# Pair layer of a four-layer graph network: shifted engine orders, folded gate weights, marks by broadcast DMA

## The edit

In the pair layer the marks are no longer multiplied out by TensorE: two DMAs per group broadcast them to `mk` in SBUF, [128, 512] bf16, eight buffers, and both scans read that. `WF = W2 Wg` and `BF = b2 Wg + bg` are computed once, so that the gate matmul reads `hid` directly, and the ScalarE step that wrote `inter` is gone; the multiply adds the bias and reads `p_inter` from PSUM. `p_got` and `p_inter` have two PSUM banks. The steps stand in new orders with new lags, and the loop is unrolled by eight. The gather code is as before.

```diff
-        return self.base // slots if self.it is None else self.it * (UNROLL // slots) + self.base // slots
-def run_ticks(eng, a, b, steps):
+        return self.base // slots if self.it is None else self.it * (self.unroll // slots) + self.base // slots
+def run_ticks(eng, a, b, steps, settled=LAG + AHEAD, unroll=UNROLL):
...
 
     end = min(b, NG)
-    count = max(end - max(a, LAG + AHEAD), 0) // UNROLL
+    count = max(end - max(a, settled), 0) // unroll
...
-            for t in range(end - count * UNROLL, end - (count - 1) * UNROLL):
+            for t in range(end - count * unroll, end - (count - 1) * unroll):
...
-def edges_3(nc, sb, ps, sem, ix, marks, tabg, start, next_start, t2, ident, sel2, w2b, b2b, w2g, b2g):
+def edges_3(nc, sb, ps, sem, ix, marks, tabg, start, next_start, t2, ident, w2b, b2b, w2g, b2g):
+    MARKS, LAGS, ROUND = 8, 4, 8
     with Stage(nc) as c:
-        W2, WG = sb(c, "W2", [P, P]), sb(c, "WG", [P, P])
-        B2, BG = sb(c, "B2", [P, 1]), sb(c, "BG", [P, 1])
+        W2, WG, W2T, WF = (sb(c, n, [P, P]) for n in ("W2", "WG", "W2T", "WF"))
+        B2, BG, BF = (sb(c, n, [P, 1]) for n in ("B2", "BG", "BF"))
         first = [sb(c, f"first{i}", [P, C, 2, D]) for i in range(AHEAD)]
...
+        mk = [sb(c, f"mk{i}", [P, W], BF16) for i in range(MARKS)]
         got = [sb(c, f"got{i}", [P, C, 2, D]) for i in range(AHEAD)]
-        starts, own, pre, hid, inter, gate, gated, run = (
+        starts, own, pre, hid, gate, gated, run = (
+            [sb(c, f"{n}{i}", [P, W]) for i in range(2)] for n in ("starts", "own", "pre", "hid", "gate", "gated", "run"))
         rows = [sb(c, f"rows{i}", [P, 2, C, D]) for i in range(2)]
-        p_first, p_got, p_inter, p_gate, p_own, p_sum = (
-            ps(c, n, [P, C * P]) for n in ("p_first", "p_got", "p_inter", "p_gate", "p_own", "p_sum"))
+        p_first, p_gate = (ps(c, n, [P, C * P]) for n in ("p_first", "p_gate"))
+        p_got, p_inter = ([ps(c, f"{n}{i}", [P, C * P]) for i in range(2)] for n in ("p_got", "p_inter"))
         p_out = [ps(c, f"p_out{i}", [P, C, P]) for i in range(2)]
-        zeroed, weights_in = (sem(c, n) for n in ("zeroed", "weights_in"))
+        zeroed, weights_in, folds, folded = (sem(c, n) for n in ("zeroed", "weights_in", "folds", "folded"))
         first_in, got_in = ([sem(c, f"{n}{i}") for i in range(AHEAD)] for n in ("first_in", "got_in"))
+        mk_in = [sem(c, f"mk_in{i}") for i in range(MARKS)]
         stored = [sem(c, f"stored{i}") for i in range(2)]
...
+        def each(eng, *steps):
+            run_ticks(eng, 0, NG + 1 + max(lag for lag, _ in steps), steps, MARKS + LAGS, ROUND)
...
                 def load(g):
-                    s, row = g.slot(AHEAD), snapped(sp, g.row)
-                    wait_from(sp, remarked, g.n - AHEAD + 1)
+                    s, m, row = g.slot(AHEAD), g.slot(MARKS), snapped(sp, g.row)
+                    wait_from(sp, summed, g.n - MARKS + 1)
+                    for h in range(2):
+                        at = slice(h * D, (h + 1) * D)
+                        sp.dma_start(mk[m][at, 0:g.w], marks[1][h, 0:1, ds(row, g.w)].to_broadcast((D, g.w))).then_inc(mk_in[m], 16)
+                    wait_from(sp, turned_first, g.n - AHEAD + 1)
                     for h in range(2):
                         sp.dma_start(first[s][0:g.p, :, h, :], by_edge(start, h, row, g.w)).then_inc(first_in[s], 16)
-                    sp.dma_start(mk[s][:, 0:g.w], marks[1][:, 0, ds(row, g.w)]).then_inc(first_in[s], 16)
                     sp.dma_start(both_halves(next_start, row, g.w), zeros[0:g.p, :, :]).then_inc(blanked, 16)
 
-                each_group(sp, (0, load))
+                each(sp, (0, load))
...
                 pe.wait_ge(weights_in, 128)
+                nc.tensor.transpose(p_gate[:, 0:P], W2[:, :], ident[:, :]).then_inc(folds, 1)
+                pe.wait_ge(folded, 1)
+                nc.tensor.matmul(p_inter[0][:, 0:P], W2T[:, :], WG[:, :], start=True, stop=True)
+                nc.tensor.matmul(p_inter[1][:, 0:1], WG[:, :], B2[:, :], start=True, stop=True).then_inc(folds, 1)
+                pe.wait_ge(folded, 3)
+                def interact(g):
+                    s = g.slot(2)
+                    pe.wait_ge(relued, g.n + 1)
+                    wait_from(pe, products, g.n - 1)
+                    nc.tensor.matmul(p_inter[s][:, 0:g.w], W2[:, :], hid[s][:, 0:g.w], start=True, stop=True).then_inc(mixed, 1)
+                    wait_from(pe, gates, g.n)
+                    nc.tensor.matmul(p_gate[:, 0:g.w], WF[:, :], hid[s][:, 0:g.w], start=True, stop=True).then_inc(scored, 1)
 
...
-                def gate_scores(g):
-                    pe.wait_ge(biased, g.n + 1)
-                    wait_from(pe, gates, g.n)
-                    nc.tensor.matmul(p_gate[:, 0:g.w], WG[:, :], inter[g.slot(2)][:, 0:g.w], start=True, stop=True).then_inc(scored, 1)
                 def first_rows(g):
                     s = g.slot(AHEAD)
-                    pe.wait_ge(first_in[s], 48 * g.turn(AHEAD) + 48)
+                    pe.wait_ge(first_in[s], 32 * g.turn(AHEAD) + 32)
                     wait_from(pe, started, g.n)
                     turn_to_features(nc, p_first, first[s], g, ident).then_inc(turned_first, 1)
-                    wait_from(pe, owned, g.n)
-                    nc.tensor.matmul(p_own[:, 0:g.w], sel2[:, :], mk[s][:, 0:g.w], start=True, stop=True).then_inc(marked, 1)
 
                 def gathered_rows(g):
                     s = g.slot(AHEAD)
                     pe.wait_ge(got_in[s], 128 * g.turn(AHEAD) + 128)
-                    wait_from(pe, added, g.n)
-                    turn_to_features(nc, p_got, got[s], g, ident).then_inc(turned_got, 1)
-                def marks_again(g):
-                    wait_from(pe, summed, g.n)
-                    nc.tensor.matmul(p_sum[:, 0:g.w], sel2[:, :], mk[g.slot(AHEAD)][:, 0:g.w], start=True, stop=True).then_inc(remarked, 1)
-                def interact(g):
-                    pe.wait_ge(relued, g.n + 1)
-                    wait_from(pe, biased, g.n)
-                    nc.tensor.matmul(p_inter[:, 0:g.w], W2[:, :], hid[g.slot(2)][:, 0:g.w], start=True, stop=True).then_inc(mixed, 1)
-                each_group(pe, (3, turn_back), (2, gate_scores), (0, first_rows), (2, marks_again), (1, gathered_rows), (1, interact))
+                    wait_from(pe, added, g.n - 1)
+                    turn_to_features(nc, p_got[g.slot(2)], got[s], g, ident).then_inc(turned_got, 1)
+                each(pe, (2, interact), (4, turn_back), (0, first_rows), (1, gathered_rows))
...
                 def gates_of(g):
+                    s = g.slot(2)
                     act.wait_ge(scored, g.n + 1)
                     wait_from(act, products, g.n - 1)
-                    nc.scalar.activation(gate[g.slot(2)][:, 0:g.w], p_gate[:, 0:g.w], ACT.Sigmoid, bias=BG[:, 0:1]).then_inc(gates, 1)
-                    nc.scalar.activation(hid[g.slot(2)][:, 0:g.w], pre[g.slot(2)][:, 0:g.w], ACT.Relu).then_inc(relued, 1)
+                    nc.scalar.activation(gate[s][:, 0:g.w], p_gate[:, 0:g.w], ACT.Sigmoid, bias=BF[:, 0:1]).then_inc(gates, 1)
...
+                def relu(g):
+                    s = g.slot(2)
+                    act.wait_ge(added, g.n + 1)
+                    wait_from(act, scored, g.n - 1)
+                    nc.scalar.activation(hid[s][:, 0:g.w], pre[s][:, 0:g.w], ACT.Relu).then_inc(relued, 1)
+                act.wait_ge(folded, 3)
+                each(act, (2, gates_of), (4, to_rows), (0, start_rows), (1, relu))
...
+                dve.wait_ge(folds, 1)
+                nc.vector.tensor_copy(W2T[:, :], p_gate[:, 0:P]).then_inc(folded, 1)
+                dve.wait_ge(folds, 2)
+                nc.vector.tensor_copy(WF[:, :], p_inter[0][:, 0:P]).then_inc(folded, 1)
+                nc.vector.tensor_tensor(BF[:, :], p_inter[1][:, 0:1], BG[:, :], ALU.add).then_inc(folded, 1)
+                def multiply(g):
+                    s = g.slot(2)
+                    dve.wait_ge(gates, g.n + 1)
+                    dve.wait_ge(mixed, g.n + 1)
+                    wait_from(dve, summed, g.n - 1)
+                    nc.vector.scalar_tensor_tensor(out=gated[s][:, 0:g.w], in0=p_inter[s][:, 0:g.w], scalar=B2[:, 0:1], in1=gate[s][:, 0:g.w],
+                                                   op0=ALU.add, op1=ALU.mult).then_inc(products, 1)
 
                 def spread(g):
-                    s = g.slot(2)
-                    dve.wait_ge(marked, g.n + 1)
+                    s, m = g.slot(2), g.slot(MARKS)
+                    dve.wait_ge(mk_in[m], 32 * g.turn(MARKS) + 32)
                     dve.wait_ge(started, g.n + 1)
                     wait_from(dve, owned, g.n)
                     wait_from(dve, added, g.n - 1)
-                    nc.vector.tensor_tensor_scan(own[s][:, 0:g.w], p_own[:, 0:g.w], starts[s][:, 0:g.w],
+                    nc.vector.tensor_tensor_scan(own[s][:, 0:g.w], mk[m][:, 0:g.w], starts[s][:, 0:g.w],
```

(69 more changed lines are left out.)

## The computation

```python
pair_emb = concatenate([node_emb[src], node_emb[dst]], axis=-1)
h = relu(pair_emb @ W1 + b1)
interaction = h @ W2 + b2
gate = sigmoid(interaction @ Wg + bg)
gated = interaction * gate
summed = segment_sum(gated, src, num_segments=N)
pooled = summed / maximum(counts, 1.0)[:, None]
```

## Baseline

| what | value |
|---|---|
| time, median of three | 6083.81 us |
| profiled execution | 6079.56 us, span 6077.8 us |
| busy over the span | PE 3883.2, DVE 3818.0, POOL 3787.4, ACT 2023.3 us |
| pair layer's gathers (L1202) | from 1545.9 to 3525.1 us, x1568, mean 958 ns, median 947 ns |
| the same gathers in the fourth layer (L1431) | x1568, mean 1076 ns |
| from 2000 to 2500 us (pair layer) | PE 325.57, DVE 184.90, ACT 149.04, POOL 379.21 us busy; granted clock 0.68; DMA share 0.39 |

### One profiled run, no edit

How to read it: one execution, slowest core, us unless ns; L and a number is a source line. 1 busy time by engine, 2 the same in 40 slices (tenths; PEclk the granted TensorE clock), 3 DMA queues, 4 the chain that set the end, 5 groups by cost and what they waited for, 6 DMA issues and landing times. The chain is left out here.

```text
span 6077.8 us, 60643 instructions
## 1 busy us (share of the span) xinstructions
PE 3883.2 (64%) x12687; PEld 2019.4 (33%) x12687; DVE 3818.0 (63%) x4325; ACT 2023.3 (33%) x3588; POOL 3787.4 (62%) x3651
## 2 busy tenths in 40 slices
PE   4666764343566666666666616877887877778760
PEld 2444543121223333223332303433443333333330
DVE  9999897134233333333333333888888888888875
ACT  2334442131222223223222302444444444444430
POOL 5341002532777777777777746777777777777762
PEclk8667775675676666776667655777777777777765
DMA  5555557733343433333333313333333333333320
GB/s 152 173 160 167 166 168 133 152 136 127 95 106 102 106 104 104 104 104 104 104 104 104 104 26 69 82 82 79 80 80 78 81 82 82 81 78 82 81 62 21
DMA packets 1316454, 623.73 MB, mean 103 GB/s; under 512 B 1042878, under 2 KB 1197092, under 8 KB 1315474
## 3 DMA queue, kind: packets, MB, share of 16 engines
q1 hardware_dynamic: 1040822, 290.96, 21.0%
q0 software_dynamic: 116160, 120.71, 10.1%
q10 hardware_dynamic: 159390, 211.24, 9.6%
HBM read 293.72 MB, written 328.85 MB: 102 GB/s over the span
## 5 line engine op out<-in xcount | busy, mean ns | idle before, releaser
L1431 POOL DMA_INDIRECT got<-tabg,ix x1568 | 1686.7, 1076 | 478.0 <-issue 478.0
L1202 POOL DMA_INDIRECT got<-tabg,ix x1568 | 1502.3, 958 | 481.9 <-issue 477.9
L168 PEld LDWEIGHTS p_out<-ident,run 128*128 128x128 f32 (+1 forms) x3136 | 560.7, 217 | 539.9 <-issue 407.3
L161 PE MATMUL p_got<-ident,got 128*128 128x128 f32 x1568 | 339.4, 354 | 594.9 <-DMA got<-tabg,ix 593.8
L168 PE MATMUL p_out<-ident,run 128*128 128x128 f32 (+1 forms) x3136 | 702.2, 379 | 24.4 <-DVE run L1319 16.6
L1311 DVE TENSOR_TENSOR gated<-inter,gate 128x512 f32<-128x512 f32 x196 | 135.7, 693 | 735.6 <-ACT gate L1260 735.6
L1244 PE MATMUL p_inter<-hid,W 128*128 128x512 f32 x392 | 374.6, 1055 | 297.5 <-ACT hid L1265 297.5
L441 DVE TENSOR_TENSOR_SCAN run<-p_mk,run,feat 128x512 f32<-128x512 f32 x390 | 476.3, 1262 | 15.0 <-PE p_mk L498 10.6
L161 PEld LDWEIGHTS p_got<-ident,got 128*128 128x128 f32 x1568 | 216.6, 175 | 760.0 <-DMA got<-tabg,ix 688.2
L1305 DVE TENSOR_TENSOR pre<-own,p_got 128x512 f32<-128x512 f32 x196 | 134.4, 686 | 508.4 <-PE p_got L161 508.4
L1485 PE MATMUL p_logit<-act_in,AT 128*128 128x512 f32 x392 | 276.9, 795 | 228.1 <-DVE act_in L1597 227.7
(11 more groups left out here) (285 smaller groups left out, 7510.8 us busy)
## 6 DMA issues: line engine op xcount, KB each, us to landing
t<-rows ACTq DMA_DIRECT2D x195, 512.0 KB, 2.9
first<-start SPq DMA_DIRECT2D x780, 128.0 KB
t<-rows ACTq DMA_DIRECT2D x195, 288.0 KB
got<-tabg,ix POOLq DMA_INDIRECT x3136
start<-zeros SPq DMA_DIRECT2D x100, 500.0 KB
ea<-in_ea_dram SPq DMA_DIRECT2D x390, 128.0 KB
start<-zeros SPq DMA_DIRECT2D x195, 256.0 KB
t<-rows ACTq DMA_DIRECT2D x195, 256.0 KB
```

What stands on the lines that cost most here:

```text
L161: mm = nc.tensor.transpose(bank[0:q, cc * P:cc * P + g.p], by_edges[0:g.p, cc, :, :].rearrange("p h f -> p (h f)"), ident[0:g.p, 0:g.p])
L168: mm = nc.tensor.transpose(bank[0:g.p, cc, :], by_place(t, g)[:, :, cc], ident[:, :])
L1202: nc.gpsimd.indirect_dma_start(got[s][0:g.p, cc, h, :], None, tabg, bass.IndirectOffsetOnAxis(ap=ix[0:g.p, g.n, h, cc:cc + 1], axis=0)).th ...
L1431: nc.gpsimd.indirect_dma_start(got[s][0:g.p, cc, h, :], None, tabg, bass.IndirectOffsetOnAxis(ap=ix[0:g.p, g.n, h, cc:cc + 1], axis=0)).th ...
```

## A guess before measuring

GpSimd's gathers were taken to bound the pair layer. Holds of 0.6 us less 0.09 us for the product, times 196 groups, gave +100 us; the forecast was 6170 us, range 6085 to 6255.

## On the chip

The edit hardly moved the run time (+0.36%).

The changed kernel took 6103.04 us (median of nine executions, 6099.8 to 6108.51), the kernel before on the same chip 6082.94 us; the ratio is 1.0036 (95% interval 1.0025 to 1.0046). It is slower by 20 us. The forecast was 6170 us: right in direction, the time within the range, the size more than four times too large (+86 us against +20).

A forecast was written before the change was run, and what follows sets the result against it.

The forecast's parts named there:

- GpSimd's gathers bound the kernel before: Pair layer: GpSimd waits for no other engine, 10.1 us per group of eight gathers, 1984 us for 196 groups.
- Lags and orders are off the path and worth nothing: Pair layer: removed mark matmuls, bias step and gate matmul's wait, and moved lags, are by themselves worth about nothing.
- A gather that starts inside a two-input SBUF scan is held until the scan ends: Pair layer, shared SBUF port: such a gather takes 1.42 us instead of 0.95, ending 0.75 us after the scan.
- A hold of 0.6 us per group, 0 to 1.2 by chance of phase: Pair layer: about one gather start per group falls into the first scan, held 0 to 1.2 us, on average 0.6.
- the product that no longer has two SBUF inputs: Pair layer: moving the product to PSUM gives back 11 ns per gather, 0.09 us per group, 17 us in all.
- The other side, gathers that meet no scan and a kernel of 6067 us: Scans hold no gather, or bf16 marks don't take the port; product's 17 us returns; faster by over 0.2%: chance 0.10.

## Review

### Why the prediction had the direction right and the size wrong

**The main cause.** The pair layer went from 10.10 to 10.27 us per group because the new orders close a loop of dependences through VectorE, ScalarE and TensorE (add, relu, two matmul steps, sigmoid, output rows' copy and store issue, start rows' copy, spread scan, accumulate scan, next add) that takes 10.24 us on average from group 50 on (10.1 to 10.5 from group to group), longer than the 10.0 us that GpSimd needs for its eight gathers; and because the scans, which now read two SBUF inputs, hold gathers. Either limit keeps the period where it is. The runs were made on other chips, where the kernel before took 6073 us and, for the last of them, 6070 us; the ratios to it are to be compared with the changed kernel's 1.0036. With the holds taken away (one scan input in PSUM) gathers fell from 979 to 943 ns on average and the kernel still took 6094 us (1.0034); with the loop shortened alone (start rows copied before output rows) 6101 us (1.0045); with both 6049 us (0.9961). Cutting the loop elsewhere, by putting the add ahead of the scans, gave 6052 us (0.9968) with the same PSUM inputs.

The loop is that long at the lower of TensorE's two clock levels: 390 of 392 and 368 of 392 of its matmuls ran wholly at 1.2 GHz. By an estimate from matmuls of the kernel before that ran at 2.4 GHz (0.69 and 0.60 us instead of 1.14 and 1.06), it would take about 8.4 us there and bind nothing; no run tried it. In the three kernels with a period of 10.24 us the clock's rises also came once per group at even spacing; what that has to do with the pace, and with the two limits being so nearly equal, is open.

**GpSimd's gathers bound the kernel before: right.** In the kernel before GpSimd waited for no engine and VectorE waited 488 us for gathered rows between 1600 and 3500 us. With nothing in its way GpSimd's starts took 1956 us instead of 1979, and the kernel with both edits was 0.4% faster than the kernel before.

**Lags and orders are off the path and worth nothing: wrong.** Two steps failed, and this is the one in the mechanism; taken alone it would have made the forecast too low. The forecast looked at TensorE's busy share of 65% and took the slack for safe. A busy share says nothing about the length of a loop. In the new order VectorE queues the add of a group behind the spread scan of the next group, which waits for the start rows' copy, which stands in ScalarE's queue behind the sigmoid and the output rows, which wait for TensorE, which waits for the relu of the group before. No engine of the loop is busy for much over half the time (from 2000 to 2500 us VectorE 181, ScalarE 120, TensorE 267 of 500 us), yet it takes 10.20 us from add to add in the group read from the timeline, and the wait ahead of the add fell from 488 us to 2.2 us. With the holds gone the loop alone cost 2202.6 - 2159.1 = 44 us.

**A gather that starts inside a two-input SBUF scan is held until the scan ends: right.** In the changed kernel 192 of 196 gathers that started in the spread scan took over 1.0 us; with one scan input in PSUM none of the 1568 exceeded 0.981 us. The marks being bf16 did not spare them. The Trainium skill, page "SBUF — State Buffer", section "SBUF: two separate sides", states such an exclusive lock between a VectorE operation with two SBUF inputs and a GpSimd operation that reads SBUF; the traces agree with it for a gather that starts inside such an operation. By the same section whichever of the two starts first blocks the other for its whole length. A block of VectorE is not to be seen here: of the changed kernel's 196 spread scans 193 started over 0.1 us into a gather, and the 185 between 1600 and 3500 us took 1.283 to 1.287 us.

**A hold of 0.6 us per group, 0 to 1.2 by chance of phase: this term was mis-sized.** This is the other step that failed, and the one that made the forecast too high. It measured 49.7 us over 196 groups, 0.25 per group, instead of 0.6; with it the forecast's own sum is 0.25 - 0.09 = 0.16 per group, 32 us, which is what the pair layer measured. The start of a gather is not spread evenly over the scan. GpSimd, left to itself, is 0.22 us per group faster than the loop. So its start creeps earlier against the scan until it falls inside; it is then held to the scan's end, and one group later the corresponding start comes that 0.22 us earlier against the scan and is held for that again. The trace bears this out: in each group from 52 to 180 the third gather alone is held, by 0.10 to 0.49 us and on average by 0.22, which is 10.24 - 10.02. From there on the hold is the difference of two periods, not the mean of a random wait, and in this kernel it is largely a symptom: taking it away altogether brought the pair layer only from 2213.6 to 2202.6 us. For the kernel with the loop shortened alone this account does not do: VectorE waits ahead of the add there, and the gathers are still held by 0.26 us per group; why by so much is open. That kernel (1.0045) also shows that the direction was no luck: the holds without the long loop make the kernel slower as well.

**What came of the sum.** The forecast had +0.6 per group for holds, -0.09 for the product that no longer has two SBUF inputs, and 0 for the orders: +0.51 x 196 = 100 us; the forecast of 6170 us stands 14 us below that sum, without a reason given. Measured in the pair layer is +32.0 us, 0.16 per group. The medians differ by 20 us; in the two profiles the unchanged fourth layer makes up the rest, by a stretch 12.6 us shorter, of which it isn't shown how much is scatter and how much goes with the change.

**The other side, gathers that meet no scan and a kernel of 6067 us, did not come about**, but a kernel without holds and without the long loop shows that it was the smaller part of what was to be had: 6049 us where the kernel before took 6073.

### What to carry to other kernels

When a change reorders the steps of an in-order pipeline, write down the loop that it closes (each engine's queue order is a link, not only the semaphores) and add the durations from the timeline; compare the sum with the period of the bottleneck, whatever the busy shares are. Take matmul durations at the clock that the stretch is granted. In the profile, the sign of such a loop is that the wait for the supposed bottleneck's product vanishes. If one of two near-equal limits is removed and nothing moves, remove both before dropping either theory.

### What the runs showed of the hardware

- A hold on a shared resource can keep a faster engine in step with a slower loop, so that it never shows a wait: GpSimd's idle time was all "issue" in the changed kernel, and became 40.1 us of waiting for TensorE only when the holds were gone.
- The spread scan with bf16 marks in SBUF is no faster than the one with marks in PSUM: 1284 ns in the changed kernel, 1277 ns before.
- Some 30,000 more DMA packets (25 MB) in the pair layer, with the DMA share rising from 0.39 to 0.45, did not lengthen a gather: the median was 947 ns with them and without on the same chip (944 both ways on another chip).
- The pair layer's matmuls of 128x512 fp32 took 1.14 and 1.06 us at a granted clock of 1.2 GHz and 0.69 and 0.60 us at 2.4 GHz.
